# The first stage reordered over the engines, and the routing's first layer as three f16 products instead of f32

## The chip, the cores and the metric

The program runs on one core of a Trainium2 chip. The time is the device time of one execution in microseconds. A core has five engines that run side by side and meet at semaphores: TensorE (PE in the profile; its weight loads are PEld), VectorE (DVE), ScalarE (ACT), GpSimd (POOL) and SyncE (SP), which issues most of the plain DMAs. GpSimd issues the indirect ones, the gathers and scatters.

## What is computed

A graph layer and a mixture-of-experts layer over 6250 nodes of 256 features and 100,000 edges sorted by destination.

```python
feat = layernorm(x)
out_deg = max(segment_sum(1, src), 1)
t1  = feat @ W1
msg = (t1[src] + feat[src] * feat[dst] @ W2) / (sqrt(out_deg[src]) * sqrt(out_deg[dst]))
x  += normalize(leaky_relu(where(in_cnt > 0, t1 + segment_sum(msg, dst), 0) + b))
xf = layernorm(x);  H = gelu(xf @ F1 + b1)            # 256 -> 1024
probs = softmax(H @ Wg + bg);  e = argmax(probs)      # 8 experts
out = x + probs[e] * (H @ Wd[e] + bd[e])
```

F1 stands for the second layer's W1; in the kernel it is `w1`, and the graph layer's matrices are `gnn_w1` and `gnn_w2`.

## The kernel before, in words

Nodes are cut into NT = 49 tiles of 128 rows, edges into NG = 196 groups of 4 x 128. Every engine has its own program, written out in order by hand, and the semaphores between them are set by hand too. There are four stages.

*The front.* `xs` holds all of x in SBUF (in the tile `big`). ScalarE sums each of the 49 tiles (L600), GpSimd turns the sums into negative means (L523, `nmean`, 128x49), ScalarE squares the centred tiles and sums again (L600), takes a root (L613) and centres tiles 0 to 23 (L615), while VectorE centres tiles 24 to 48 (L776). Beside that the out-degrees are counted by a histogram: in 28 turns VectorE compares the low and high digits of the indices with digit patterns in bf16 (L751, two operations a turn, three buffers `bins`), and TensorE adds the products (L1193, 28 a turn). After turn NAT = 12 VectorE casts the edge lists to float (L769), TensorE transposes them (L1186), and after turn 16 VectorE copies the results from PSUM to `src_idx` and `dstf` (`table`, L761 and L762). When all is there, VectorE computes the row scales `gsc` (semaphore `scales`), tests whether any group of edges leaves its window of 64 nodes (L801 to L810), and the table of scaled rows is written as a pair of f16 numbers, high part and remainder, in seven chunks of seven tiles: ScalarE makes the high part of six tiles (L631), VectorE that of the seventh (L817) and all seven remainders (L823); SyncE stores each chunk to `g_scratch` in DRAM (L420) out of three ring slots. GpSimd meanwhile clears the accumulator (L519) and the row of counts (L520).

*The edge loop*, NI = 49 iterations of four groups. GpSimd gathers four times 128 rows of the table per group (L530, 16 gathers an iteration) into four slots; a slot is free again when its segment's products are done. VectorE builds the one-hots (L876), TensorE sums the segments (L1241, L1244), VectorE adds them up (L886, L887). From the third iteration on, one node tile per iteration is finished as well: transposes, the graph layer (L1278), norms (`embedding`, `tile_norm`), and the routing, which is xn transposed in f32 (L1286), times `w1_sb` in f32 (`hidden_bank`, L1293), Gelu (L651), gates (L1254). `tile_norm` also splits the normalized row into an f16 pair (L934, L936), which SyncE stores with x as the token row (L451), and then reloads `xcat` (L446). Wd comes in during the iterations from SEG1 = 5 on; sixteen iterations take its maxima (L977), `set_scales` turns the maxima of Wd, w1 and b1 into powers of two, and sixteen more, 22 to 37, split Wd in place into f16 pairs (L1011, L1012, L1015, all on VectorE).

*Between*: the last tiles, the split of w1 into an f16 pair on GpSimd (L556, L558, L560), then the routing: ranks, slots, one-hots (L1095, L1105, L377).

*The token loop*: 56 blocks of 128 tokens sorted by expert, gathered, multiplied with the f16 pairs of w1 and Wd (three products each: high x high, high x low, low x high; L1396 and L1408), scattered to the output.

Of the kernel before, what the change touches and what calls it, by code (L numbers as in the profile page):

```python
# [31 lines left out]
P = 128  # L32
# [65 lines left out]
def build(nc, x, src, dst, gnn_w1, gnn_w2, gnn_b, w1, b1, wg, bg, wd, bd, out):  # L98
    ctx = ExitStack()
    with ctx:  # L100
# [39 lines left out]
        w1_sb = arena[:, WORK:WORK + KD * HID].rearrange("p (k n) -> p k n", k=KD)  # L140
# [68 lines left out]
        zero_col = sb("zero_col", [P, 1])  # L209
        junk = [xin[:, :], emb[:, :], emb2[:, :], sqj[:, :]]  # L210
# [22 lines left out]
        w1h = acc1[:, EX * D:EX * D + KD * HID].bitcast(F16).rearrange("p (a k n) -> p a k n", a=2, k=KD)  # L233
# [76 lines left out]
        g_hi_dve = sem("g_hi_dve"); g_hi = sem("g_hi"); g_lo = sem("g_lo")  # L310
        g_stored = [sem(f"g_stored{s}") for s in range(3)]; acc_zero = sem("acc_zero")
        zero_set = sem("zero_set"); dve_centred = sem("dve_centred"); digit_set = sem("digit_set")
# [24 lines left out]
        scales_set = sem("scales_set"); wd_max = sem("wd_max"); wd_split = sem("wd_split"); w1_hi = sem("w1_hi")  # L337
# [14 lines left out]
        CT = NT // 2  # L352
        NAT = 12
        STORES = [len(range(q, NT // GC, 3)) for q in range(3)]
# [6 lines left out]
        def edge_loop(eng, body, at_wd1=None):  # L361

            for i in range(SEG1):
                body(i)
            for i in range(SEG1, NI):
                if at_wd1 is not None and i == WD1:
                    at_wd1()
                body(i)

# [12 lines left out]
        def _(sp):  # L382
# [8 lines left out]
            sp.dma_start(xs[0:LASTN, NT - 1, :], x[(NT - 1) * P:N, :]).then_inc(x_in[6], 16)  # L391
            for k, e in enumerate((src, dst)):
# [6 lines left out]
                             e[FULLR * P:NE].rearrange("(p c) -> p c", p=1)).then_inc(edges_in, 16)  # L399

# [9 lines left out]
            for dst_t, src_t in (  # L410
                (gw_sb[:, 0:KD, :], gnn_w1.rearrange("(k p) n -> p k n", p=P)),
                (gw_sb[:, KD:2 * KD, :], gnn_w2.rearrange("(k p) n -> p k n", p=P)),
                (w1_sb[:, :, :], w1.rearrange("(k p) n -> p k n", p=P)),
# [4 lines left out]
            for c in range(7):  # L418
                sp.wait_ge(g_lo, c + 1)
                sp.dma_start(g_dram[GC * c * P:GC * (c + 1) * P, :].rearrange("(t p) d -> p t d", p=P),  # L420
                             gout[:, c % 3, :, :, :].rearrange("p t a d -> p t (a d)")).then_inc(g_stored[c % 3], 16)
# [32 lines left out]
            for i in range(NI):  # L454
                if SEG1 <= i < SEG1 + WI:
# [35 lines left out]
        def _(pool):  # L491
# [4 lines left out]
            pool.memset(nat_i[0][:, NB - 1, :], -1).then_inc(pads_set, 1)  # L496
# [21 lines left out]
            pool.memset(zeros_h[:, :], 0.0).then_inc(consts, 1)  # L518
            pool.memset(zero_a, 0.0).then_inc(acc_zero, 1)  # L519
# [5 lines left out]
            wait_count(pool, flag_ready, 1)  # L525
            for q in range(3):
                wait_count(pool, g_stored[q], STORES[q] * 16)

# [3 lines left out]

            general = pool.value_load(flag_i[0:1, 0:1], min_val=0, max_val=1)
            with pool.If(general != 0):
                with pool.Fori(0, NG) as n:
# [4 lines left out]
                wait_count(pool, slow_sum, NG * NSW + 1)  # L540

# [10 lines left out]
            w1_flat = w1_sb[:, :, :].rearrange("p k n -> p (k n)")  # L552
            w1_parts = w1h.rearrange("p a k n -> p a (k n)")
            wait_count(pool, scales_set, 1)
            w1_scaled = hf.rearrange("p b n -> p (b n)")
            pool.tensor_scalar(w1_scaled, w1_flat, scale[:, 1:2], None, ALU.mult).then_inc(w1_hi, 1)  # L556
            wait_count(pool, w1_hi, 1)
# [175 lines left out]
        def _(dve):  # L733
# [284 lines left out]
            for i in range(WD0):  # L1018
                body(i)
# [431 lines left out]
```

## Time and profile before

| | us |
|---|---|
| median of 3 runs (lowest, highest) | 1621.17 (1619.31, 1621.94) |
| the profiled execution | 1620.23 |
| its span, first to last instruction | 1618.5 |
| first gather of the edge loop begins | 131.94 |
| granted TensorE clock, mean | 0.778 of full speed |

Busy time is given for each engine, overlaps between engines included, so the shares do not add up to one. The chain of waits is followed back from the last instruction, at each step to what released it; its durations add up to the span. In timeline rows the columns are start, duration, engine, line, operation, tile written and tiles read, count, and in brackets how long the engine stood idle before and what ended that.

### The profile page before, as it was taken

To read this page: it belongs to the slowest core of one execution; us is meant where nothing else is said; L and a number is where in the kernel's file an instruction comes from. 1 tells how busy PE (TensorE), PEld (TensorE's weight loads), DVE (VectorE), ACT (ScalarE), POOL (GpSimd) and SP (SyncE) were. 2 spreads that over 40 slices of the span, in tenths; PEclk is the share of its full clock that TensorE was granted. 3 is DMA by queue.
4 is the path that set the end of the run, shared out by engine and by line. 5 is a ranking of instruction groups with operands and counts; after the bars stand their busy time and mean duration, and the time that the engine had idled before them with its cause. 6 is when DMAs were issued, how large, how long until landed. Compare 5 with 4: busy or idle time off the path is not lost.

```text
span 1618.5 us, 34206 instructions
## 1 busy us (share of the span) xinstructions
PE 1111.4 (69%) x12266; PEld 959.8 (59%) x12267; DVE 844.5 (52%) x2080; ACT 619.3 (38%) x1604; POOL 956.2 (59%) x932
## 2 busy tenths in 40 slices
PE   7921366766666677666666666666726888888885
PEld 6921355655555565555555555555625877777775
DVE  9992244444444455555555544444575555555553
ACT  5670033333333333333333333333313555555553
POOL 8305777777777777777777777777431322233321
PEclk9755577677777777767767777777857999999998
DMA  6044445555554444444444444444101222222210
GB/s 193 2 142 138 118 141 153 156 154 158 156 156 151 146 124 126 127 127 128 127 125 128 127 131 130 131 129 128 48 33 40 60 61 57 59 58 58 59 54 21
DMA packets 108442, 176.38 MB, mean 109 GB/s; under 512 B 35886, under 2 KB 71305, under 8 KB 108196
## 3 DMA queue, kind: packets, MB, share of 16 engines
q0 software_dynamic: 44800, 123.90, 26.5%
q1 hardware_dynamic: 63524, 50.93, 10.4%
q8 instruction: 72, 1.18, 0.3%
q14 instruction: 46, 0.38, 0.1%
HBM read 149.02 MB, written 26.61 MB: 109 GB/s over the span
## 4 chain that ended last, share of the span: by engine, by line
POOL 47%; issue 19%; DVE 14%; DMA 8%; PE 6%; ACT 5%; DVEq 1%; POOLq 0%; ACTq 0%
POOL arena L530 46%; DMA arena<-tok_scratch,gring 6%; DVE arena L751 5%; ACT accT L714 4%; PE bkH L1396 3%; DVE arena L823 1%; DMA arena<-g_scratch,src_idx 1%; DVE arena L1141 1%; DVE arena L1158 1%; DVE arena L1153 1%; DVE accT L1105 1%; DVEq L1149 1%; POOL out L578 1%; PE bkL L1383 1%; PE bkE L1278 1%
## 5 line engine op out<-in xcount | busy, mean ns | idle before, releaser
L530 POOL DMA_INDIRECT arena<-g_scratch,src_idx x784 | 770.4, 983 | 314.7 <-issue 312.8
L1241 PE MATMUL bkA<-tile_bufs,arena 128*128 128x64 f16 x3136 | 165.3, 218 | 367.8 <-DMA arena<-g_scratch,src_idx 366.0
L1241 PEld LDWEIGHTS bkA<-tile_bufs,arena 128*128 128x128 f16 x3136 | 145.0, 115 | 412.6 <-DMA arena<-g_scratch,src_idx 366.2
L886 DVE TENSOR_TENSOR accT<-bkA,accT 128x128 f32 x196 | 57.2, 292 | 331.8 <-PE bkA L1244 331.1
L578 POOL DMA_INDIRECT out<-arena,sring x56 | 57.0, 1018 | 248.4 <-DVE arena L1158 179.5
L1293 PE MATMUL bkH<-arena 128*128 128x128 f32 x1536 | 186.7, 281 | 0.0
L1293 PEld LDWEIGHTS bkH<-arena 128*128 128x128 f32 x1536 | 177.7, 194 | 10.1 <-issue 10.0
L1278 PE MATMUL bkE<-arena,tile_bufs 128*128 128x256 f32 x392 | 178.1, 634 | 0.0
L658 ACT ACTIVATE sqj<-emb 128x256 f32<-128x256 f32 x49 | 20.4, 416 | 393.2 <-DVE emb L914 366.7
L1141 DVE TENSOR_SCALAR arena<-accT,scale 128x512 f16<-128x512 f32 x112 | 55.8, 498 | 159.0 <-ACT accT L714 154.1
L1278 PEld LDWEIGHTS bkE<-arena,tile_bufs 128*128 128x128 f32 x392 | 121.3, 325 | 26.1
L651 ACT ACTIVATE arena<-bkH,b_sb 128x128 f32<-128x128 f32 x384 | 104.2, 382 | 0.6
L714 ACT ACTIVATE accT<-bkH,b_sb,inv 128x128 f32<-128x128 f32 x224 | 81.3, 466 | 23.9 <-PE bkH L1396 23.9
L714 ACT ACTIVATE accT<-bkA,b_sb,inv 128x128 f32<-128x128 f32 x224 | 81.1, 468 | 21.8 <-PE bkA L1396 21.8
L876 DVE TENSOR_TENSOR tile_bufs<-iota_f,rel 128x256 f16<-128x256 f32 x197 | 82.9, 421 | 6.8 <-DMA g_scratch<-arena 3.0
L1143 DVE SCALAR_TENSOR_TENSOR arena<-accT,scale,arena 128x512 f16<-128x512 f32 x112 | 84.1, 751 | 4.0
L1396 PE MATMUL bkH<-arena,accT 128*128 128x128 f16 x1344 | 83.4, 224 | 0.0
L667 ACT ACTIVATE arena<-bkL 128x256 f32<-128x256 f32 x49 | 18.9, 385 | 167.3 <-PE bkL L1286 167.3
L1396 PEld LDWEIGHTS bkH<-arena,accT 128*128 128x128 f16 x1344 | 79.7, 101 | 0.0
L1396 PE MATMUL bkA<-arena,accT 128*128 128x128 f16 x1344 | 79.6, 219 | 0.0
L1408 PE MATMUL bkC<-big,arena 128*128 x672 | 78.5, 273 | 0.7 <-DVE arena L1143 0.4
L1408 PE MATMUL bkE<-big,arena 128*128 x672 | 78.6, 273 | 0.2
(245 smaller groups left out, 1870.5 us busy)
## 6 DMA issues: line engine op xcount, KB each, us to landing
arena<-g_scratch,src_idx POOLq DMA_INDIRECT x784
tok_scratch<-tile_bufs SPq DMA_DIRECT2D x49, 256.0 KB, 2.2
big<-wd SPq DMA_DIRECT2D x16, 512.0 KB, 5.1
g_scratch<-arena SPq DMA_DIRECT2D x7, 896.0 KB, 4.0
big<-x SPq DMA_DIRECT2D x6, 1024.0 KB, 12.1
xin<-x SPq DMA_DIRECT2D x48, 128.0 KB
tile_bufs<-x SPq DMA_DIRECT2D x48, 128.0 KB
arena<-w SPq DMA_DIRECT2D x1, 1024.0 KB, 6.4
```

Source lines behind the costliest of these rows:

```text
L530: pool.indirect_dma_start(rows_h[:, s, j * 2 * D:(j + 1) * 2 * D], None, g_dram[:, :], bass.IndirectOffsetOnAxis(index, 0)).then_inc(done, 16)
L578: pool.indirect_dma_start(out[:, :], bass.IndirectOffsetOnAxis(sring[:, s:s + 1], 0), obuf[s], None, bounds_check=N - 1, oob_is_err=False) ...
L651: ins = act.activation(out_t[:, c, :], banks[b][:, (c % 4) * P:(c % 4 + 1) * P], ACT.Gelu, bias=b1_sb[:, c:c + 1])
L714: ins = act.activation(hf[:, s % 2, c * P:(c + 1) * P], hb[:, (c % 4) * P:(c % 4 + 1) * P], ACT.Gelu, bias=b1_sb[:, c:c + 1], scale=inv[:, ...
L751: ins = dve.tensor_tensor(bins[c % HR3][:, at:at + n, :], digit[:, ts].unsqueeze(1).to_broadcast([P, n, HT]), digits[:, at:at + n, :], ALU ...
L876: dve.tensor_tensor(woh[:, slot2, :, :], iota_f[:, 0:WIN].unsqueeze(1).to_broadcast([P, ET, WIN]), rel[:, bass.ds(n * ET, ET)].unsqueeze(2 ...
L1143: dve.scalar_tensor_tensor(lo, hf[:, s % 2, half], scale[:, 3:4], hi, ALU.mult, ALU.subtract)\
L1241: mm(segp[s % 2][:, h, :], rows_h[:, s, at:at + P], woh[:, s % 2, j, :], start=j + a == 0, stop=j + a == ET)
L1278: ins = mm(bkE[:, 0:D], lT[:, q, :], gw_sb[:, q, :], start=q == 0, stop=q == 2 * KD - 1)
L1293: ins = mm(out_bank[:, q * P:(q + 1) * P], w1_sb[:, k, c * P:(c + 1) * P], xT[:, 0, k, :], start=k == 0, stop=k == KD - 1)
L1396: ins = mm((bkH, bkA)[s % 2][b][:, q * P:(q + 1) * P], w1h[:, wpart, k, c * P:(c + 1) * P], xTh[:, s % 2, xpart * KD + k, :], start=n == 0 ...
L1408: ins = mm(bkY[s % 2][:, 0:D], hs[:, s % 2, hpart, c * P:(c + 1) * P], bigh[:, bass.ds(e * (2 * KH * D) + (2 * c + wpart) * D, D)], start= ...
```

## The change

1. *Loads.* The edge lists are loaded behind the first of the six big loads of x instead of behind all. w1 is no longer loaded with the graph layer's matrices but behind the stores of the table, into `big` (`w1_flat`).
2. *Front.* NAT goes from 12 to 3: the edge lists are cast after turn 3 and transposed a turn later. The copies out of PSUM (`table`) go from VectorE to ScalarE, behind the sums and ahead of its wait for `mean_ready`. All 49 tiles are centred on ScalarE. VectorE tests the windows ahead of the degrees and the scales. In the table's chunks GpSimd makes both parts of the seventh tile in three operations, each chunk is stored in two pieces (four and three tiles), and GpSimd reads the flag of the general path before it waits for the stores. Clearing the upper part of the accumulator (ScalarE) comes after the table.
3. *w1 as an f16 pair from the start.* After the loop's first iteration VectorE takes the maxima of w1 and b1 (`set_w1_scale`), ScalarE writes the high part, VectorE after the second iteration the remainder (`split_w1`). GpSimd's three operations at the end of the edge loop go.
4. *Routing in f16.* ScalarE writes the high part of the normalized row (`norm_hi`), VectorE the remainder in the fourth group of the iteration (`norm_low`); TensorE transposes the pair by four products with the f16 identity, ScalarE copies 512 columns instead of 256, and `hidden_bank` adds three f16 products for each of the two halves of x, 48 products a tile, where it made 16 in f32.
5. *Split of Wd.* High part and the copy back go to ScalarE; VectorE keeps the remainder, in four pieces.

```diff
-            for c in range(6):
-                sp.dma_start(xs[:, 8 * c:8 * c + 8, :], ...).then_inc(x_in[c], 16)
+            load_x(0)
             sp.wait_ge(pads_set, 4)
...
+            for c in range(1, 6):
+                load_x(c)
...
-        CT = NT // 2
-        NAT = 12
+        NAT = 3
+        GQ = 4
...
+            pool.wait_ge(hist_prep, 3)
             pool.memset(zero_a, 0.0).then_inc(acc_zero, 1)
             pool.memset(cnt_row[:, :], 0.0).then_inc(acc_zero, 1)
             wait_count(pool, sums_done, 1)
             pool.tensor_scalar(nmean[:, :], ssum[:, :], -1.0 / D, None, ALU.mult).then_inc(mean_ready, 1)
+            pool.wait_ge(scales, 1)
+            pool.wait_ge(centred, 1)
+            for c in range(NT // GC):
+                t = c * GC + GC - 1
+                if c >= 3:
+                    pool.wait_ge(g_stored[c % 3], 32 * (c // 3))
+                pool.tensor_scalar(xs[:, t, :], xs[:, t, :], gsc[:, t:t + 1], None, ALU.mult).then_inc(g_tmp, 1)
+                pool.wait_ge(g_tmp, 2 * c + 1)
+                pool.tensor_copy(gout[:, c % 3, GC - 1, 0, :], xs[:, t, :]).then_inc(g_tmp, 1)
+                pool.wait_ge(g_tmp, 2 * c + 2)
+                pool.tensor_tensor(gout[:, c % 3, GC - 1, 1, :], xs[:, t, :], gout[:, c % 3, GC - 1, 0, :],
+                                   ALU.subtract).then_inc(g_pool, 1)
...
             act.sem_inc(sums_done, 1)
+            for k, (banks, out_t) in enumerate((((bkT, bkE), src_idx), (bkH, dstf))):
+                act.wait_ge(tables_t, k + 1)
+                act.activation(out_t[:, 0:4 * BR], banks[0][:, 0:4 * BR], ACT.Copy)
+                act.activation(out_t[:, 4 * BR:NET], banks[1][:, 0:NET - 4 * BR], ACT.Copy).then_inc(dst_ready, 1)
             act.wait_ge(mean_ready, 1)
...
-            for t in range(CT):
+            for t in range(NT):
                 ins = act.activation(xs[:, t, :], xs[:, t, :], ACT.Identity, bias=nmean[:, t:t + 1])
...
                 if c == NAT:
                     dve.wait_ge(edges_in, 6 * 16)
                     for k in (0, 1):
                         dve.tensor_copy(nat_f[k], nat_i[k]).then_inc(nat_ready, 1)
-                if c == NAT + 4:
-                    table((bkT, bkE), 0, src_idx, 0.0)
-                    table(bkH, 1, dstf, -1.0)
-                    dve.sem_inc(dst_ready, 1)
-            dve.wait_ge(sd_x, 1)
-            for t in range(CT, NT):
-                ins = dve.tensor_scalar(xs[:, t, :], xs[:, t, :], nmean[:, t:t + 1], None, ALU.add)
...
-                for k in range(KD):
-                    ins = tr(bkL[:, k * P:(k + 1) * P], emb2[:, k * P:(k + 1) * P], ident[:, :])
+                for q in range(2 * KD):
+                    ins = mm(bkL[:, q * P:(q + 1) * P], xparts[:, q * P:(q + 1) * P], ident_h[:, :], start=True, stop=True)
...
-                    for k in range(KD):
-                        ins = mm(out_bank[:, q * P:(q + 1) * P], w1_sb[:, k, c * P:(c + 1) * P], xT[:, 0, k, :],
-                                 start=k == 0, stop=k == KD - 1)
+                    for n, (k, wpart, xpart) in enumerate((k, wp, xp) for k in range(KD) for wp, xp in PRODUCTS):
+                        ins = mm(out_bank[:, q * P:(q + 1) * P], w1h[:, wpart, k, c * P:(c + 1) * P],
+                                 xTh[:, 0, xpart * KD + k, :], start=n == 0, stop=n == KD * len(PRODUCTS) - 1)
...
-                wd_own(dve.tensor_scalar(wtmp_h[:, :, 0, :], rows4, scale[:, 0:1], None, ALU.mult))
-                wd_own(dve.scalar_tensor_tensor(wtmp_h[:, :, 1, :], rows4, scale[:, 0:1], wtmp_h[:, :, 0, :], ...))
-                wd_own(dve.tensor_copy(piece, wtmp))
+                dve.wait_ge(wd_hi, q + 1)
+                for c in range(WC):
+                    ins = dve.scalar_tensor_tensor(wtmp_h[:, c, 1, :], wd_rows(q)[:, c, :], scale[:, 0:1], ...)
+                ins.then_inc(wd_lo, 1)
```

## Rows read from the trace of the kernel before

**Rows 1.** The page's first part: span, busy time of each engine.
```profile
span 1618.5 us, 34206 instructions
PE 1111.4 (69%) x12266; PEld 959.8 (59%) x12267; DVE 844.5 (52%) x2080; ACT 619.3 (38%) x1604; POOL 956.2 (59%) x932
```

**Rows 2.** The chain of waits over the whole span, shares by line.
```profile
by line: POOL arena L530 45.9%; issue 19.1%; DMA arena<-tok_scratch,gring 5.8%; DVE arena L751 4.6%; ACT accT L714 4.1%; PE bkH L1396 2.7%; DVE arena L823 1.2%; DMA arena<-g_scratch,src_idx 1.0%; DVE arena L1141 0.8%; DVE arena L1158 0.8%; 
```

**Rows 3.** The chain in order of time, front: start, duration, what.
```profile
57.81 30.00 DVE arena L751 x22
...
122.66 2.87 DVE arena L823 x7
...
125.54 4.52 DMA g_scratch<-arena
...
131.94 1.18 POOL arena L530
```

**Rows 4.** Timeline of GpSimd, front.
```profile
2.40 2.08 POOL L501 MEMSET ident<- 128x128 f32 x1
...
4.88 0.20 POOL L504 MEMSET row<- 128x128 f32 x1
...
17.54 5.63 POOL L520 MEMSET cnt_row<- 1x6656 bf16 x1
29.04 26.83 POOL L523 TENSOR_SCALAR nmean<-ssum 128x49 f32<-128x49 f32 x1 [5.86 <-ACTq L607]
```

**Rows 5.** Timeline of VectorE, 1.5 to 56 us.
```profile
1.52 4.31 DVE L737 CAST accT<-iota_i 128x3584 bf16<-128x3584 int32 x2 [1.39 <-POOL iota_i L494]
...
43.62 1.15 DVE L769 CAST tile_bufs<-tile_bufs 112x896 f32<-112x896 int32 x2
44.69 10.95 DVE L751 TENSOR_TENSOR arena<-big,accT 128x3584 bf16<-128x3584 bf16 x8
55.57 0.61 DVE L761 TENSOR_SCALAR src_idx<-bkT 128x448 int32<-128x448 f32 x1
```

**Rows 6.** Timeline of ScalarE, front.
```profile
55.90 0.52 ACT L600 ACTIVATE emb<-big,nmean 128x256 f32<-128x256 f32 x1 [27.00 <-POOL nmean L523]
...
80.28 1.28 ACT L613 ACT_TABLE_LOAD   x1
...
81.82 9.73 ACT L615 ACTIVATE big<-big,nmean 128x256 f32<-128x256 f32 x24
...
94.66 0.25 ACT L623 ACTIVATE deg<-deg 128x49 f32<-128x49 f32 x1 [0.95 <-DVEq L783]
96.71 7.29 ACT L631 ACTIVATE arena<-big,gsc 128x256 f16<-128x256 f32 x18 [1.81 <-DVEq L794]
```

**Rows 7.** Busy time in two stretches: PE, PEld, DVE, ACT, POOL, clock.
```profile
40.00:60.00 20.00, 18.98 (x190) 18.42 (x189) 19.83 (x20) 4.10 (x17) 15.87 (x1) 0.93 0.01 2
60.00:90.00 30.00, 29.91 (x313) 28.65 (x312) 30.00 (x30) 29.97 (x105) 0.00 (x0) 0.50 0.01 1
```

**Rows 8.** The loop: gathers alone in two windows, all engines in one, two groups of VectorE and one of ScalarE.
```profile
376.90:581.30 204.40, 155.71 (x160) 0.76 0.50 150
581.30:917.40 336.10, 258.06 (x256) 0.73 0.43 126
...
377.00:581.40 204.40, 133.58 (x1495) 114.37 (x1494) 97.24 (x305) 72.86 (x173) 155.65 (x161) 0.76 0.50 150
...
L1011 DVE TENSOR_SCALAR arena<-big,scale 128x1024 f16<-128x1024 f32 x16 | 12.1, 753 | 2.4 <-DVE cnt_row L887 0.3
...
L1015 DVE COPY big<-arena 128x1024 f32<-128x1024 f32 x16 | 11.1, 694 | 2.3
...
L704 ACT ACTIVATE arena<-bkT 128x512 f16<-128x512 f32 x28 | 16.7, 597 | 99.8 <-PE bkT L1383 99.8
```

**Rows 9.** Timelines behind the loop, GpSimd first, then VectorE.
```profile
1151.28 5.43 POOL L556 TENSOR_SCALAR accT<-arena,scale 128x2048 f32<-128x2048 f32 x1 [10.39 <-DVE tile_bufs L902]
...
1152.87 2.40 DVE L924 SCALAR_TENSOR_TENSOR tile_bufs<-emb,rn,tile_bufs 128x256 f32<-128x256 f32 x1
...
1157.06 1.86 DVE L934 TENSOR_SCALAR tile_bufs<-emb 128x256 f16<-128x256 f32 x1
1158.96 4.25 DVE L936 SCALAR_TENSOR_TENSOR tile_bufs<-emb,tile_bufs 128x256 f16<-128x256 f32 x1
...
1169.90 0.48 DVE L924 SCALAR_TENSOR_TENSOR tile_bufs<-emb,rn,tile_bufs 128x256 f32<-128x256 f32 x1 [3.15 <-DMA tile_bufs<-x]
...
1172.18 0.29 DVE L934 TENSOR_SCALAR tile_bufs<-emb 128x256 f16<-128x256 f32 x1
1172.51 0.43 DVE L936 SCALAR_TENSOR_TENSOR tile_bufs<-emb,tile_bufs 128x256 f16<-128x256 f32 x1
```

**Rows 10.** The chain in order of time, behind the loop.
```profile
1163.23 2.00 DMA tok_scratch<-tile_bufs
1165.24 4.56 DMA tile_bufs<-x
```

More of the change, by code:

```diff
@@ L350, in build @@
         block = ctx.enter_context(nc.Block())
-        CT = NT // 2
-        NAT = 12
-        STORES = [len(range(q, NT // GC, 3)) for q in range(3)]
+        NAT = 3
+        STORES = [2 * len(range(q, NT // GC, 3)) for q in range(3)]
+        GQ = 4
         SEG1 = LATE + 3
@@ L540, in _ @@
                 wait_count(pool, slow_sum, NG * NSW + 1)
+            for q in range(3):
+                pool.wait_ge(g_stored[q], STORES[q] * 16)
             for i in range(NI):
@@ L681, in body @@
                 tile_head(t + 1)
+                splits = WD1 <= i < WD1 + WI
+                if splits:
+                    if i == WD1:
+                        act.wait_ge(scales_set, 1)
+                    else:
+                        act.wait_ge(wd_split, i - WD1)
+                    act.activation(wtmp_h[:, :, 0, :], wd_rows(i - WD1), ACT.Copy, scale=scale[:, 0:1])\
+                        .then_inc(wd_hi, 1)
                 tile_norms(t)
+                if splits:
+                    act.wait_ge(wd_lo, i - WD1 + 1)
+                    act.activation(wd_rows(i - WD1).rearrange("p c n -> p (c n)"), wtmp, ACT.Copy).then_inc(wd_split, 1)
                 if begun:
@@ L787, in _ @@
             dve.tensor_copy(base_i[:, :], basef[0:1, :])
+            d, rc = dstf[:, 0:NET], rel[:, 0:NET]
+            own(dve.tensor_tensor(rc.rearrange("p (n j) -> p n j", j=ET), d.rearrange("p (n j) -> p n j", j=ET),
+                                  basef[:, :].unsqueeze(2).to_broadcast([P, NG, ET]), ALU.subtract))
+            own(dve.tensor_scalar(viol, rc, 0.0, None, ALU.is_lt))
+            own(dve.scalar_tensor_tensor(viol2, rc, float(WIN), viol, ALU.is_ge, ALU.add))
+            own(dve.scalar_tensor_tensor(viol, d, 0.0, viol2, ALU.is_ge, ALU.mult))
+            dve.memset(rel[:, NET:NET + ET], -FAR)
+            dve.tensor_tensor(viol2[:, 0:NG], basef[:, :], limf[:, :], ALU.is_lt)
+            own(dve.tensor_reduce(small[:, 0:1], viol, AX.X, ALU.add))
+            own(dve.tensor_reduce(small[:, 1:2], viol2[:, 0:NG], AX.X, ALU.add))
+            dve.tensor_tensor(small[:, 2:3], small[:, 0:1], small[:, 1:2], ALU.add).then_inc(viol_ready, 1)
+            dve.wait_ge(hist_used, HC + 1)
+            own(dve.tensor_scalar(deg[:, :], bkC[:, 0:NT], 1.0, None, ALU.max))
+            dve.sem_inc(deg_read, 1)
             dve.wait_ge(sd_x, 1)
@@ L969, in body @@
                         tile_norm(t)
-                    elif tile and has_gates(t):
-                        take_logits(t - 2)
+                    elif tile:
+                        norm_low(t)
+                        if has_gates(t):
+                            take_logits(t - 2)
                 assert loop_own.k == OWN_EDGE + (OWN_TILE if tile else 0)
@@ L1033, in _ @@
             tile_norm(NT - 2)
+            norm_low(NT - 2)
             embedding(NT - 1, False)
@@ L1037, in _ @@
             tile_norm(NT - 1)
+            norm_low(NT - 1)
             for t in (NT - 2, NT - 1):
```

198 lines of the change are left out of this document (99 added, 99 removed).

## The prediction

> **What bounds the kernel now.** I read the page's totals first: a span of 1618.5 us (the profiled execution took 1620.23 us, 1.7 around the span; the median of three is 1621.17, 0.9 more, which I leave aside), with no engine over 70% busy [rows 1]. So the bound differs by stage, and the chain of waits says where: GpSimd's gathers (L530) are 45.9% of it, then come the feed-forward stage and, with 4.6%, the histogram's comparisons on VectorE [rows 2]. There are three stretches. The front, up to the first gather at 131.94 us, is one chain: VectorE's one-hots to 87.81, seven chunks of the scaled table (3.23 us apart, the last ending at 125.53) and their last store of 4.52 us [rows 3]. The loop then issues 784 gathers back to back, some 1.27 us each; TensorE, VectorE and ScalarE fit beside them. The last stretch, from 1231 us on, is the token loop, whose instructions the change keeps. A microsecond in the front or between loop and token loop counts in full; one on PE, ACT or DVE inside the loop counts only if GpSimd feels it.
>
> One row of the front decides the case. GpSimd's nmean, a 128x49 multiplication, arrives at 29.04 us and ends at 55.87: 26.83 us for next to nothing [rows 4]. All through it VectorE runs two-source bf16 comparisons and two casts without a break, and the multiplication ends 0.30 us after VectorE turns to L761, which reads PSUM [rows 5]. ScalarE waits 27.00 us for it [rows 6]. So GpSimd is shut out of its read while VectorE streams, and the table copies of turn 16 let it in.
>
> **The front after the change.** The edge tables' copies leave VectorE for ScalarE, and the integer-to-float casts come after turn 3. From turn 4 to the end of turn 27 nothing but comparisons is left on VectorE. ScalarE's sums still end near 30 us (28.9 to 33: five x loads now queue behind the edge lists), so nmean arrives again inside the stream, and now it has to wait for the end of it.
> 1. End of the stream. Before, 87.81; the break for the tables, 55.57 to 57.81, goes (-2.2): 85.6. The casts now start nine turns earlier, 43.62 - 9 x 2.727 = 19.1 us [rows 3, 5], while GpSimd fills cnt_row, 17.54 to 23.17 [rows 4]. The rows show the reverse case: the identity's memset took 2.08 us beside a VectorE cast, its equal 0.20 after it [rows 4, 5]. So the cost lies between 0 and 4.0 us (23.17 - 19.1); I take 4.0, since those two kinds of instruction did exclude each other: 89.6 us.
> The Trainium skill (SBUF — State Buffer, section "Who interferes with whom") says that whichever of the two issues first keeps the shared pair for the whole instruction; by it this term is 4.0 us, without it anything from nothing. That GpSimd's memset can hold up a cast no row here shows.
> 2. nmean ends 0.4 later: 90.0. Squares, table load and root took 81.82 - 55.90 = 25.9 [rows 6]: 115.9.
> 3. Centring: all 49 tiles on ScalarE now, where it had 24 in 9.73 us and VectorE the rest in parallel [rows 6]: 49 x 0.405 = 19.9, so 135.8.
> 4. Degree root and the four small VectorE operations to the scales: 94.66 to 96.7, 2.0 [rows 6]: 137.8, against 96.7. The violation test, 5 to 6 us on VectorE after the scales before, is now done in VectorE's idle time and is off the path.
> 5. Seven chunks. VectorE and ScalarE have six tiles each, at 0.41 us both (2.87 / 7 and 7.29 / 18) [rows 3, 6], 2.5 a chunk. GpSimd has the seventh in three operations; its nearest row is 5.43 us for 2048 columns [rows 9], 0.68 for 256, so up to 2.0 a chunk. If all overlaps the pitch is 2.5; if the two exclude each other throughout, 4.5. VectorE's second source stands in SBUF here as in the one-hots, so I expect some exclusion: 3.4. With 0.9 to begin and a last store of three tiles instead of seven (1.9 to 4.52, I take 2.5) this is 27.2, between 20.9 and 36.9: 165.0.
> 6. First gather: 1.9 us after the last landing before, 0.3 to 1.9 now that the flag is read ahead of the stores' wait; 0.8 taken: 165.8, against 131.94. **Front: +33.9.**
>
> **The loop.** In the sixteen iterations that split Wd, 336.10 us, an iteration takes 21.01; in the ten before them, 204.40 us, 20.44 [rows 8]. The excess, 0.57 x 16 = 9.1 us, lies in the gathers' own time (1.008 against 0.973 us each) and in iterations that hold the VectorE instructions L1011 (753 ns) and L1015 (694 ns) [rows 8]. Both move to ScalarE; the third, with two sources, stays as four pieces. Bounds 0 and -10; I take -9. All else in the loop costs nothing while the gathers cover it: W1's load, maximum, scale and split in turns 0 to 2 hold VectorE and TensorE up for some 5 us twice (2048 columns reduced, then eight 256-wide pieces at about 0.45); a gather waits only for the segment three slots back, one slot being 5.1 us. The hidden layer changes from 16 f32 products to 48 f16 ones of 128 columns, the copy of x doubles in width, ScalarE gets one more 256-wide operation per tile: the slack of these engines is a third of the time or more (TensorE 133.58 busy of 204.40) [rows 8]. If the cover were gone, the added ScalarE work alone would be 0.6 x 49, some 29 us (0.4 for a 256-wide operation, and 0.2 for the copy, 0.597 at 512 columns [rows 8]).
>
> **After the loop.** GpSimd's W1 split starts at 1151.28 and VectorE's operations beside it stretch: L924 2.40, L934 1.86, L936 4.25 us [rows 9]. The same three take 0.48, 0.29 and 0.43 for the next tile [rows 9], so 7.3 us go, on the path, since store (2.00) and reload (4.56) of the last tile's row follow them [rows 10]. The new way to the last tile's logits goes through norm_hi (ScalarE), norm_low (VectorE) and wider copies, where the transposes began at once: three operations near 0.43, +1.3. **After the loop: -6.0.**
>
> The sum: 1620.2 + 33.9 - 9 - 6 = 1639.1 us, 1.1% slower.
>
> **Rivals.** (A) The forecast, with its parts at their bounds: without the cast's wait 1635; with pitch 2.5 as well, 1629; with pitch 4.5 and Wd's split giving back nothing, 1656. Chance 0.82.
>
> (B) nmean gets in early, the result is faster. The mechanism: TensorE falls behind at the edge tables' transposes, VectorE has to wait for a bins buffer, and GpSimd slips into that gap. It decides from the point at which a gap opens after nmean is ready (about 31 us) and well before 60. For it: the transposes now come at turn 4, right ahead of nmean; at the lower clock of 0.50 TensorE was 29.91 busy of 30.00 us in the same loop [rows 7], so it has little to catch up with. Against it: the same 14 transposes before opened no gap, and the mean clock was 0.93 there [rows 7]. Its time: mean and variances end near 60 and centring near 80, both ahead of the stream's end at 85.6 to 89.6; then the violation test and small work that took 96.7 to 103.3 before, 6.6, and 2.0 more to the scales, 96; plus 27.2 and 0.8, first gather at 124, -8. With -15 from loop and tail: **1597**, range 1588 to 1606. Chance 0.15.
> The lock rule of the page named above would let GpSimd in at any gap, so by it B needs one gap only; the row agrees in so far as one break at 55.57 was enough.
>
> (C) The two cancel: nmean gets in late in the stream (a gap at turn 20, where TensorE takes the broadcast of the bases), some 18 us before its end. Then the front costs +16 and the rest gives 15 back: 1621, within 0.2%. Chance 0.03.
>
> (D) The scaled table becomes GpSimd's: nmean as in A, and GpSimd's three operations are shut out until VectorE stands at a ring slot not yet stored, so that stores queue behind the first missing half. For it: the two-source operations come at the same 0.41 as ScalarE's output, leaving no gap. It is A with the pitch near 4.5: 1647. It is inside A's chance, a quarter of it.
>
> **How the numbers follow.** The likeliest is A, 1639. Its own range is 1625 to 1652: down by the cast (4), the pitch (6) and rest (4), up by the pitch (8) and Wd's split (5); both extremes at once are unlikely. That holds nearly all of A's 0.82, so it is the range given; B lies outside as the 2 in 10 left out. About 0.2% (3.2 us) is what a measurement of this kernel can tell from no change. Faster 0.15 (B), same 0.03 (C), slower 0.82.
>
> **What would show it.** nmean's instruction on GpSimd: 55 to 60 us long and ending within 1 us of the last comparison (A), or under 20 (B). VectorE's casts after turn 3: starting or ending at 23.2, not 19.1. ScalarE's first square at about 90, the scales at about 138, the first gather at about 166. The gathers of the split iterations at 0.97 to 0.98 us instead of 1.008. L924 of tile 47 under 0.6 us. I would be wrong if any gap in VectorE's stream between 31 and 85 us lets GpSimd in, or if the loop's iterations grow beyond 20.5 us because ScalarE's longer order delays what frees the gather slots.

## The result and the profile after

The changed kernel has two times. Its first four executions took 1592.33, 1597.52, 1634.78 and 1636.04 us (median 1616.15), seven more later 1592.79, 1596.20, 1596.37, 1629.09, 1630.70, 1634.09 and 1634.57; nothing lies between 1598 and 1629. The comparison with the kernel before (median 1620.97) leaves the long ones out and gives a ratio of 0.984 (interval 0.981 to 0.9871), 1.6% less time; the same for the second series is 0.9838, 0.9811 to 0.9865. The long ones lie 0.4 to 0.9% above the kernel before. TensorE's granted clock does not tell the groups apart: 0.744 to 0.802 in the short ones, 0.738 to 0.804 in the long ones. Forecast were 1639 us as the likeliest (0.82) and 1597 as a rival (0.15). Since two groups so far apart need a cause, the experiments look for it before anything else.

The profiled execution took 1597.52 us. The page's first part, as in [rows 1]:

```profile
span 1595.8 us, 35970 instructions
...
PE 1074.1 (67%) x13150; PEld 924.8 (58%) x13151; DVE 799.4 (50%) x2016; ACT 731.4 (46%) x1715; POOL 922.3 (58%) x950
```

The chain of waits in the front, which answers to [rows 3] (L790 are the comparisons, L800 the casts):

```profile
19.23 4.93 DVE tile_bufs L800 x2
24.17 65.30 DVE arena L790 x48
...
97.60 0.24 DVE nb L829
...
120.26 3.81 DMA g_scratch<-arena
...
124.85 1.38 POOL arena L555
```

The stream of comparisons ends at 89.47, the scales are there at 97.5, the last half store lands at 124.07, the first gather begins at 124.85, 7.1 us earlier than before.

The timeline of GpSimd, against [rows 4]: clearing the count row, nmean, the first three operations of the table's seventh tile.

```profile
17.52 5.63 POOL L536 MEMSET cnt_row<- 1x6656 bf16 x1
35.93 1.27 POOL L539 TENSOR_SCALAR nmean<-ssum 128x49 f32<-128x49 f32 x1 [12.78 <-ACTq L626]
97.60 0.95 POOL L547 TENSOR_SCALAR big<-big,gsc 128x256 f32<-128x256 f32 x1 [60.40 <-DVEq L828]
98.62 0.63 POOL L549 CAST arena<-big 128x256 f16<-128x256 f32 x1
99.33 0.72 POOL L551 TENSOR_TENSOR arena<-big,arena 128x256 f16<-128x256 f32 x1
```

nmean is the surprise: 1.27 us instead of 26.83, though VectorE's stream is as dense as before. The engines' busy time (PE, PEld, DVE, ACT, POOL, clock), first for the stretch in which nmean ran and then for those of [rows 7], shows VectorE busy 10.00 of 10 and 49.97 of 50 us, so no gap let nmean in:

```profile
30.00:40.00 10.00, 10.00 (x99) 9.98 (x98) 10.00 (x8) 9.88 (x45) 1.27 (x1) 1.00 0.19 28
...
40.00:60.00 20.00, 20.00 (x221) 20.00 (x219) 20.00 (x16) 20.00 (x82) 0.00 (x0) 1.00 0.01 2
60.00:90.00 30.00, 30.00 (x322) 29.64 (x320) 29.97 (x25) 23.15 (x59) 0.00 (x0) 1.00 0.01 2
```

The loop, gathers alone, answering to [rows 8]: iterations 22 to 37 and the ten behind them.

```profile
571.45:898.66 327.21, 249.21 (x256) 0.73 0.44 130
898.66:1100.20 201.54, 152.81 (x160) 0.70 0.45 132
```

Three groups of the loop (busy time, mean ns of one, idle time before):

```profile
L673 ACT ACTIVATE arena<-bkH,b_sb,inv 128x128 f32<-128x128 f32 x384 | 139.6, 470 | 0.6
L1329 PE MATMUL bkH<-arena 128*128 128x128 f16 x2304 | 138.7, 221 | 0.0
...
L1044 DVE SCALAR_TENSOR_TENSOR arena<-big,scale,arena 128x256 f16<-128x256 f32 x64 | 26.8, 480 | 2.4
```

Behind the loop, in the chain's order, against [rows 9, 10]:

```profile
1127.73 3.73 PE bkE L1314 x8
...
1138.41 2.01 DMA tok_scratch<-tile_bufs
1140.44 4.75 DMA tile_bufs<-x
...
1150.83 5.72 ACT arena L673 x16
...
1158.28 0.18 DVE logits L962
```

The whole span divides like this (each figure is read off the trace: start of the first gather; from there to the end of the 784th, with iterations 22 to 37 apart; to the first gather of tokens; to the end). "Late" and "ScalarE" are two of the experiments below, each by its one profile.

| us | before | changed, short | changed, long | late | ScalarE |
|---|---|---|---|---|---|
| nmean ends | 55.87 | 37.20 | 89.86 | 89.97 | 36.34 |
| first gather | 131.94 | 124.85 | 164.32 | 164.41 | 124.65 |
| loop | 1008.96 | 995.45 | 991.31 | 989.61 | 993.80 |
| of it iterations 22 to 37 | 336.08 | 327.21 | 325.56 | 323.75 | 327.67 |
| between | 87.35 | 86.01 | 84.95 | 84.94 | 86.60 |
| token loop | 390.26 | 389.49 | 386.80 | 387.42 | 388.80 |

### The profile page after: what moved, and what is told of

The parts are those of the page before. It is cut to its first block, busy times and chain, and to the rows that moved or that the text cites. A ratio compares the mean times of both kernels' runs of the same rounds, so it can differ in the third digit from the quotient of the medians.

```text
span 1595.8 us, 35970 instructions
## 1 busy us (share of the span) xinstructions
PE 1074.1 (67%) x13150; PEld 924.8 (58%) x13151; DVE 799.4 (50%) x2016; ACT 731.4 (46%) x1715; POOL 922.3 (58%) x950
## 3 DMA queue, kind: packets, MB, share of 16 engines
q0 software_dynamic: 44800, 123.90, 27.2%
## 4 chain that ended last, share of the span: by engine, by line
POOL 45%; issue 19%; DVE 13%; DMA 9%; PE 8%; ACT 5%; DVEq 1%; POOLq 0%; ACTq 0%
POOL arena L555 44%; DMA arena<-tok_scratch,gring 6%; DVE arena L790 5%; ACT accT L752 4%; PE bkH L1438 3%; DMA arena<-g_scratch,src_idx 3%; PE bkE L1314 1%; DVE arena L841 1%; DVE arena L1176 1%; DVE arena L1193 1%; DVE arena L1188 1%; PE bkA L1277 1%; DVE accT L1140 1%; DVEq L1184 1%; POOL out L597 1%
## 5 line engine op out<-in xcount | busy, mean ns | idle before, releaser
L555 POOL DMA_INDIRECT arena<-g_scratch,src_idx x784 | 756.9, 965 | 246.2 <-issue 235.2
L1277 PE MATMUL bkA<-tile_bufs,arena 128*128 128x64 f16 x3136 | 171.2, 222 | 389.3 <-DMA arena<-g_scratch,src_idx 380.9
L1314 PE MATMUL bkE<-arena,tile_bufs 128*128 128x256 f32 x392 | 173.1, 619 | 0.0
L673 ACT ACTIVATE arena<-bkH,b_sb,inv 128x128 f32<-128x128 f32 x384 | 139.6, 470 | 0.6
L1329 PE MATMUL bkH<-arena 128*128 128x128 f16 x2304 | 138.7, 221 | 0.0
L1329 PEld LDWEIGHTS bkH<-arena 128*128 128x128 f16 x2304 | 130.7, 99 | 9.7 <-issue 9.7
L1314 PEld LDWEIGHTS bkE<-arena,tile_bufs 128*128 128x128 f32 x392 | 120.3, 322 | 26.4
L1438 PE MATMUL bkH<-arena 128*128 128x128 f16 x1344 | 83.1, 224 | 0.0
L1438 PE MATMUL bkA<-arena 128*128 128x128 f16 x1344 | 79.6, 219 | 0.0
L1438 PEld LDWEIGHTS bkH<-arena 128*128 128x128 f16 x1344 | 79.4, 101 | 0.1
L1229 PE MATMUL bkC<-arena 128*128 128x49 bf16 x784 | 73.2, 271 | 7.4 <-DVE arena L790 7.4
```

The costliest lines, as they stand in the source:

```text
L555: pool.indirect_dma_start(rows_h[:, s, j * 2 * D:(j + 1) * 2 * D], None, g_dram[:, :], bass.IndirectOffsetOnAxis(index, 0)).then_inc(done, 16)
L673: ins = act.activation(out_t[:, c, :], banks[b][:, (c % 4) * P:(c % 4 + 1) * P], ACT.Gelu, bias=b1_sb[:, c:c + 1], scale=inv[:, 0:1])
L1229: ins = mm(bkC[:, 0:NHI], bins[c % HR3][:, 0:NLO, t], bins[c % HR3][:, NLO:NLO + NHI, t], start=False, stop=False, skip_group_check=True)
L1277: mm(segp[s % 2][:, h, :], rows_h[:, s, at:at + P], woh[:, s % 2, j, :], start=j + a == 0, stop=j + a == ET)
L1314: ins = mm(bkE[:, 0:D], lT[:, q, :], gw_sb[:, q, :], start=q == 0, stop=q == 2 * KD - 1)
L1329: ins = mm(out_bank[:, q * P:(q + 1) * P], w1h[:, wpart, k, c * P:(c + 1) * P], xTh[:, 0, xpart * KD + k, :], start=n == 0, stop=n == KD * ...
```

## The experiments

**The same kernel again.** 

> The changed kernel once more, unchanged. Theory L (a lock between VectorE's stream of two-source comparisons and GpSimd's small read, and whether nmean slips in between two of them differs from execution to execution): the times fall into two groups with nothing between, 1592 to 1598 and 1633 to 1638 us, and the profiled execution has an nmean of under 2 us or of about 50 us, the first gather at 125 or at 165. Rival T (nothing to do with nmean; the chip or its clock is disturbed): times spread without two groups, or the long ones with nmean short.

Two groups, and this time the profiled execution is one of the long ones (1629.09 us). GpSimd's timeline:

```profile
36.10 53.76 POOL L539 TENSOR_SCALAR nmean<-ssum 128x49 f32<-128x49 f32 x1 [12.92 <-ACTq L626]
137.06 0.95 POOL L547 TENSOR_SCALAR big<-big,gsc 128x256 f32<-128x256 f32 x1 [47.21 <-DVEq L828]
```

VectorE's, with the end of the stream:

```profile
32.27 57.19 DVE L790 TENSOR_TENSOR arena<-big,accT 128x3584 bf16<-128x3584 bf16 x42
89.38 0.25 DVE L804 CAST limf<-lim_i 128x196 f32<-128x196 int32 x1
89.55 0.35 DVE L806 COPY basef<-bkL 128x196 f32<-128x196 f32 x1
```

nmean arrives 0.17 us later than in the short execution and then stands for 53.76 us. It ends 0.31 us behind the start of the copy L806, which reads PSUM; the cast L804 ahead of it, which reads SBUF, did not let it in. The scales come at 137.06 instead of 97.60, the first gather at 164.32 instead of 124.85, 39.5 us later. The rest of the execution was 7.9 us shorter, which no run explains, so that the spans differ by 31.6. The groups are theory L's, two of the long times (1629.09 and 1630.70) a little under its 1633.

**nmean forced behind the stream.** 

> GpSimd also waits for the last of the 28 turns of comparisons before nmean, so nmean always comes after the stream. Theory L: every execution takes what the long group of the changed kernel takes, 1633 to 1638 us, with the scales at about 137 us and the first gather near 165. Rival T: the long group had another cause, so this kernel is somewhere else, or is itself split in two groups 40 us apart.

```diff
             wait_count(pool, sums_done, 1)
+            pool.wait_ge(hist_oh, HC)
```

1628.13, 1630.84, 1637.51 and 1645.88 us, ratio 1.0095 (1.0059 to 1.0131), first gather 164.41. One lies within the long group's 1629 to 1636, one 1 us below, one 1.5 and one 10 us above; none is short. A late nmean is enough to make the long times, and the first gather comes when it comes in the long execution (164.32). The profile also shows what nmean takes once the comparisons are over:

```profile
89.61 0.36 POOL L540 TENSOR_SCALAR nmean<-ssum 128x49 f32<-128x49 f32 x1 [66.47 <-DVE arena L791]
```

**nmean on ScalarE.** 

> nmean is computed on ScalarE, right behind its own sums; GpSimd reads nothing of SBUF during the stream. Theory L: one group only, 1591 to 1598 us, first gather at 124 to 125. Rival T: two groups as before, since nothing disturbed is touched.

```diff
-            wait_count(pool, sums_done, 1)
-            pool.tensor_scalar(nmean[:, :], ssum[:, :], -1.0 / D, None, ALU.mult).then_inc(mean_ready, 1)
...
-            act.sem_inc(sums_done, 1)
+            act.activation(nmean[:, :], ssum[:, :], ACT.Copy, scale=-1.0 / D).then_inc(mean_ready, 1)
```

1590.64 to 1598.32 us, one group; ratio 0.9834 (0.9807 to 0.9861), first gather 124.65. Later kernels with the same edit (three below, 11 executions) had no long time either.

**A break in the stream after turn 10.** 

> nmean stays on GpSimd; the four copies of the edge tables go back to VectorE, after turn 10, where they read PSUM and make a break in the stream at about 43 us. Theory L: nmean ends at the latest 0.3 us after the break begins, as it did in the kernel before, so one group: 1594 to 1601 us, the stream's end 2.2 us later than 89.4. Rival T: two groups 40 us apart. If only the transposes' place or the engine of the copies mattered, and not the break, the long time could remain.

```diff
-            for k, (banks, out_t) in enumerate((((bkT, bkE), src_idx), (bkH, dstf))):
-                act.wait_ge(tables_t, k + 1)
-                act.activation(out_t[:, 0:4 * BR], banks[0][:, 0:4 * BR], ACT.Copy)
-                act.activation(out_t[:, 4 * BR:NET], banks[1][:, 0:NET - 4 * BR], ACT.Copy).then_inc(dst_ready, 1)
...
+                if c == 10:
+                    for k, (banks, out_t) in enumerate((((bkT, bkE), src_idx), (bkH, dstf))):
+                        dve.wait_ge(tables_t, k + 1)
+                        dve.tensor_copy(out_t[:, 0:4 * BR], banks[0][:, 0:4 * BR])
+                        own(dve.tensor_copy(out_t[:, 4 * BR:NET], banks[1][:, 0:NET - 4 * BR]))
+                        dve.sem_inc(dst_ready, 1)
```

1595.00 to 1598.57 us, one group, ratio 0.9846 (0.9824 to 0.9868), first gather 127.08. The profiled execution had let nmean in at once (35.97 to 37.20), so it doesn't show the break at work; the four times alone speak for it, and [rows 5, 6] show such a break ending the wait in the kernel before. With 5 short of 11 in the changed kernel, four short ones in a row would come by chance about once in 23 series. The edit also takes the copies off ScalarE, and no run separates that from the break.

**Seven arrivals.** What lets nmean in early? In the two profiled executions where it got in, it arrived 0.97 and 1.00 us into a long comparison (2.01 us; a turn is a long and a short one of 0.86). I made it arrive elsewhere, by a semaphore and by clearing a scratch row first.

> nmean stays on GpSimd but waits for the end of the 12th turn's second comparison, so that it arrives about 0.1 us into the next long comparison (2.01 us). So far nmean got in when it came 0.97 and 1.00 us into a long one and not when it came 1.11 or 1.73 us into it. Theory P (what counts is where in the long comparison it arrives; early enough, it goes in ahead of the short one): it gets in at every execution, nmean about 2.2 us, time 1595 to 1603 us (nmean at 47 instead of 37 us is hidden). Rival Q (chance at each of the boundaries, or the distance to the stream's begin): mixed times.

> The same, but behind the wait GpSimd first clears a scratch row of 1400 bf16 (about 1.2 us by the 5.63 us of 6656), so that nmean arrives about 1.3 us into the long comparison. Theory P: never in, every execution in the long group, 1626 to 1638 us, nmean ending within 1 us of the stream's end at 89.4. Rival Q: mixed times, as often short as in the kernel with the early arrival.

> nmean waits for the end of the long comparison of turn 12, so it arrives about 0.1 us into the short one (0.86 us). Theory P: less is left of the short one than the roughly 0.9 us by which the latest successful arrival preceded a boundary, so it loses this one, and what has lost once has not got in at any later boundary of the stream so far: 1626 to 1638 us in every execution. If it is in at the next boundary (long to short, 2.8 us later), then losing once is not for good, and 1595 to 1603.

> As the two with a delayed arrival, but 870 elements cleared, so that nmean arrives 0.95 to 1.0 us into the long comparison, where the two profiled executions that let it in had it. None of nine executions with an arrival at 0.1 to 0.3, 1.4 us, or in the short comparison got in. Theory R (only an arrival that meets the boundary itself is let in, a request that is already pending is not): some or all of these executions are in the short group, 1592 to 1600. Rival S (the arrival time plays no part, something else differs when the sums' end releases it, such as ScalarE's copies): all at 1632 to 1638.

> nmean behind 930 cleared elements: arrival about 1.06 us into the long comparison. Theory R (a narrow window of arrival): one of the three delays, 700, 800 or 930, has executions in the short group, 1592 to 1600 us. Rival S (the arrival's place plays no part): all three wholly in the long group, 1632 to 1642, like 870 and 1400 elements before.

> nmean behind 800 cleared elements: arrival about 0.94 us into the long comparison. Theory R: one of the three delays has executions in the short group. Rival S: all in the long group.

> nmean behind 700 cleared elements: arrival about 0.85 us into the long comparison. Theory R: one of the three delays has executions in the short group. Rival S: all in the long group.

```diff
             wait_count(pool, sums_done, 1)
+            pool.wait_ge(hist_oh, 12)
+            pool.memset(dly[:, :], 0.0)     # 700, 800, 870, 930 or 1400 elements; none for the earliest
```

For the short comparison the wait is for a semaphore that the long one of turn 12 sets.

| arrival into the comparison, us | executions | times, us |
|---|---|---|
| long, 0.27 | 3 | 1632.64 to 1639.07 |
| long, 0.86 (700) | 5 | 1632.39 to 1641.69 |
| long, 0.94 (800) | 5 | 1631.10 to 1637.98 |
| long, 1.01 (870) | 4 | 1635.46 to 1641.45 |
| long, 1.06 (930) | 4 | 1629.65 to 1638.46 |
| long, 1.44 (1400) | 3 | 1634.62 to 1636.13 |
| short, 0.27 | 3 | 1632.54 to 1634.95 |

All 27 are long, and in each profile nmean stands to the end of the stream, as here in the first:

```profile
46.15 43.70 POOL L540 TENSOR_SCALAR nmean<-ssum 128x49 f32<-128x49 f32 x1 [22.96 <-DVE arena L791]
```

Theory P fell with the first kernel: arriving early in the long comparison doesn't help. Theory R found no window either. In every profile of a kernel that has nmean on GpSimd beside the stream, it got in at the first boundary after its arrival or at none of the many that followed. In both cases it ended 0.22 to 0.23 us behind the end of the last VectorE instruction that had kept it out: a comparison at 36.98 in the two early ones, a comparison or a cast right ahead of a PSUM read in the nine others. What decides at that boundary stays open: arrivals at turn 12 behind a semaphore of VectorE or behind a memset never won, those released by ScalarE's sums at turn 8 won 5 of 11 times (and the profiled one of the kernel with the break won as well). Place in the stream and kind of release changed together in the seven, so neither is ruled out.

**The kernel before with nmean on ScalarE.** 

> The kernel before, with nmean on ScalarE behind the sums, nothing else. The wait of 27 us goes. If the break for the edge tables (55.57 us) had only kept the wait from costing anything, as the front is set by VectorE's stream to 87.81 and what follows: 1619 to 1624 us, no difference over 0.3%, ScalarE's squares done near 56 instead of 80 us and its centring too. If the wait did cost: up to 10 us faster.

The edit is the one above. Nine executions took 1622.71 to 1633.67 us, ratio 1.0036 (1.0019 to 1.0053), mostly above the 1619 to 1624 expected, and the profiled one, the longest of them, shows why it is no clean test. VectorE prepares the indices (L740, L742), GpSimd clears the accumulator (L519) and the counts (L520):

```profile
7.55 9.57 DVE L740 TENSOR_SCALAR big<-big 128x784 int32<-128x784 int32 x1
17.16 5.97 DVE L742 CAST big<-big 128x784 bf16<-128x784 int32 x1
```

```profile
7.15 9.55 POOL L519 MEMSET accT<- 128x10834 f32 x1
16.64 6.06 POOL L520 MEMSET cnt_row<- 1x6656 bf16 x1
```

In the kernel before the same two preparations take 0.64 and 0.57 us, and the clearing begins 0.1 us behind the last of them, at 8.33. Here GpSimd was 1.2 us ahead and began first; each preparation then lasted as long as the clearing beside it, and the stream began at 23.16 instead of 8.26, the first gather at 146.82 instead of 131.94. Only one of the nine was profiled; how many met this collision is not shown. The change's `pool.wait_ge(hist_prep, 3)` rules just this out.

**The same with that wait.** 

> The kernel before with nmean on ScalarE, and GpSimd's clearing of the accumulator ordered behind VectorE's four preparations of the indices, as in the change (in the first try it began 1.2 us earlier, and two preparations took 9.5 and 6.0 us beside it). If the wait of 27 us for nmean cost nothing, since the break at turn 16 ended it in time: 1618 to 1623 us, first gather at 131 to 132. If it cost something: first gather earlier than 131 and as much less time.

```diff
-            own(dve.tensor_copy(hist_hi, hist_i))
+            dve.tensor_copy(hist_hi, hist_i).then_inc(hist_prep, 1)
+            dve.wait_ge(hist_prep, 3)
...
+            pool.wait_ge(hist_prep, 3)
             pool.memset(zero_a, 0.0).then_inc(acc_zero, 1)
```

Nine executions, 1615.21 to 1623.23 us, ratio 0.9968 (0.9949 to 0.9986); nmean at 30.24 to 30.49, the first gather at 132.30. So 25 us less waiting did not bring the first gather forward (131.94 before), as expected. Most of the times lie below the 1618 to 1623 expected; that 0.3% lies elsewhere (token loop 386.31 us here, 390.26 in the profile before, and loop 1006.74 against 1008.96) and has no cause that I can name.

**Clearing the count row after the casts.** 

> The changed kernel with nmean on ScalarE, and GpSimd clears the count row only after VectorE's two casts of the edge lists, so that neither of the small pieces of GpSimd meets one that excludes it. In the traces so far the first cast began at 19.15 us and both ended only at 24.1, the clearing having run until 23.15. If the two exclude each other: casts 1.15 us, the stream's end at 85.5 instead of 89.4, first gather at 120.5 to 121, time 3.5 to 4 us under nmean on ScalarE alone, 1589 to 1594. If the casts waited for the edge lists' DMA instead: no change.

```diff
             pool.memset(zero_a, 0.0).then_inc(acc_zero, 1)
+            pool.wait_ge(nat_ready, 2)
             pool.memset(cnt_row[:, :], 0.0).then_inc(acc_zero, 1)
```

VectorE's casts, and the clearing, which now runs beside two-source comparisons and takes the same 5.63 us:

```profile
19.15 1.16 DVE L799 CAST tile_bufs<-tile_bufs 112x896 f32<-112x896 int32 x2
```

```profile
20.36 5.63 POOL L537 MEMSET cnt_row<- 1x6656 bf16 x1 [2.74 <-DVE tile_bufs L799]
```

The chain's rest of the stream (ends at 85.56 instead of 89.47):

```profile
20.30 65.26 DVE arena L789 x48
```

The first gather comes at 120.82, 3.8 us earlier than with nmean on ScalarE alone (124.65). The time is 1587.79 to 1597.30 us, median 1595.92, mostly above the 1589 to 1594 expected, ratio 0.9827 (0.9799 to 0.9855) against 0.9834: the gain of the front is in the trace, and in the total it is smaller than the spread of the loop and the token loop. Whether this version is faster than nmean on ScalarE alone can't be told from the times.

**Wd's split back on VectorE.** 

> nmean on ScalarE, and the split of Wd back on VectorE in three operations. The forecast gave the move 9.1 us. By it the sixteen iterations 22 to 37 take 21.0 us instead of 20.45, in all 336 against 327, and the time is 9 us over nmean on ScalarE, 1600 to 1607. If the gathers became shorter for another reason (they did outside these iterations too, by 0.14 us an iteration), less than 4.

```diff
-                    act.activation(wtmp_h[:, :, 0, :], wd_rows(i - WD1), ACT.Copy, scale=scale[:, 0:1])\
-                        .then_inc(wd_hi, 1)
...
-                    act.activation(wd_rows(i - WD1).rearrange("p c n -> p (c n)"), wtmp, ACT.Copy).then_inc(wd_split, 1)
...
+                dve.tensor_scalar(wtmp_h[:, :, 0, :], wd_rows(q), scale[:, 0:1], None, ALU.mult).then_inc(wd_hi, 1)
...
-                for c in range(WC):
-                    ins = dve.scalar_tensor_tensor(wtmp_h[:, c, 1, :], wd_rows(q)[:, c, :], scale[:, 0:1], ...)
-                ins.then_inc(wd_lo, 1)
+                dve.scalar_tensor_tensor(wtmp_h[:, :, 1, :], wd_rows(q), scale[:, 0:1], wtmp_h[:, :, 0, :], ...)
...
+                dve.tensor_copy(wd_rows(q).rearrange("p c n -> p (c n)"), wtmp).then_inc(wd_split, 1)
```

Its groups and, from the trace, the stretch of iterations 22 to 37: 333.92 us against 327.67 with nmean on ScalarE alone.

```profile
L1031 DVE TENSOR_SCALAR arena<-big,scale 128x1024 f16<-128x1024 f32 x16 | 12.0, 753 | 2.4 <-DVE cnt_row L893 0.3
...
L1036 DVE COPY big<-arena 128x1024 f32<-128x1024 f32 x16 | 11.1, 693 | 0.6
```

The time is 1600.39 to 1605.94 us, ratio 0.9877 (0.9849 to 0.9904). Going back is worth 6.3 us in its stretch and 7.9 in the loop, less than the 9.1 forecast but within its bounds. The edit also joins the four pieces of the remainder into one instruction again, so the 6.3 us are those of the two moved instructions and of the pieces together.

**Gelu without the scale operand.** 

> nmean on ScalarE, and the Gelu of the routing without its scale operand. It leaves out the scaling of the hidden layer, so the routing and the result are others than the reference's. In the changed kernel that activation takes 470 ns against 382 before, and the stretch from the last reload to the last logits 13.0 us against 10.3. If the scale operand is the reason: 380 ns again, 16 of them on the path, 1.4 us off that stretch; nothing in the loop, where they are hidden.

```diff
                     ins = act.activation(out_t[:, c, :], banks[b][:, (c % 4) * P:(c % 4 + 1) * P], ACT.Gelu,
-                                         bias=b1_sb[:, c:c + 1], scale=inv[:, 0:1])
+                                         bias=b1_sb[:, c:c + 1])
```

```profile
L671 ACT ACTIVATE arena<-bkH,b_sb 128x128 f32<-128x128 f32 x384 | 104.2, 383 | 0.6
```

383 ns against 470: the operand is the reason for the longer activation. The Trainium skill (ScalarE: Activation LUTs, "What ACT_TABLE_LOAD costs") gives some 93 ns for each such operand; the 87 here agree. But the stretch from the last reload's landing to the last logits is 13.2 us (1142.69 to 1155.85), not shorter than the 13.3 of the changed kernel. In this execution the chain goes through the 48 products of the last tile:

```profile
1147.38 5.10 PE bkA L1327 x48
```

They were slow here: TensorE's mean granted clock was 0.53 between 1147.4 and 1152.5, and the 48 products were busy for 5.10 us. In the profile of the changed kernel (second row) they were busy for 2.8 us, at a clock of 1.00 from 1148.5 to 1155, and were not on the chain.

```profile
1147.40:1152.50 5.10, 5.10 (x52) 5.00 (x56) 0.00 (x0) 4.33 (x13) 0.00 (x0) 0.53 0.59 214
...
1148.50:1155.00 6.50, 4.02 (x70) 3.43 (x70) 0.29 (x1) 6.05 (x15) 0.00 (x0) 1.00 0.57 204
```

So this one profile does not test whether 16 shorter activations would take 1.4 us off the path. The times are 1591.80 to 1599.23 us, no difference.

## Why the prediction was wrong

**The end of the stream** was right: 89.6 forecast, 89.47 measured. The casts stood from 19.16 to 24.17, beside the clearing that ended at 23.15, and without it they took 1.16 us and the stream ended 3.9 us earlier. The Trainium skill's rule that whoever issues first keeps the pair for the whole instruction (SBUF — State Buffer, "Who interferes with whom") had given this term 4.0; the trace agrees. The row that the term leaned on besides says less than was read from it: the clearing of 0.20 us began at 4.88, when the second of the two L737 casts was still running (to 5.83) [rows 4, 5]. So it stood beside a cast too, only not beside the first.

**nmean** is the step that failed: "nmean arrives again inside the stream, and now it has to wait for the end of it". I took one trace, in which it had lost at every boundary for 26.83 us, for a rule without exception, and allowed an early entry only through a gap that TensorE would open (rival B). No gap opened, and nmean got in between two overlapping comparisons in 5 of 11 executions. So the forecast's 0.82 and 0.15 were put on two outcomes as if the kernel had one of them; it has both, and each has about half of the executions. In the long ones everything after nmean followed the working: squares from 90, scales at 137.1 (forecast 137.8), first gather at 164.3 (165.8), 1629 to 1636 us (1639). The short ones have B's number, first gather 124.85 (124) and 1592 to 1598 us (1597), but not its mechanism, and that the number fits is partly luck: B put the stream's end in the middle between 85.6 and 89.6, and with the 89.6 of A its sum would have been 126 and 1599; and its -15 for loop and tail was met (-14.9) only because the loop gave 4.5 us more and the stretch behind it 4.7 less than forecast. The time compared is that of the short ones, so the sign was wrong. The arrival itself, expected at 29 to 33 us, was at 35.93: ScalarE waited 1.3 us longer for the first load of x and 5.6 us for the second, which now lies behind the edge lists. The stream hid that.

**The table's stage** came out right in sum, scales to last landing 26.6 us against 27.2, from two terms that were off in opposite directions. VectorE's chunks came 3.15 us apart (forecast 3.4), and the last store took 3.81 (forecast 2.5). GpSimd's three operations took 2.2 to 2.6 us a chunk (bound 2.0).

**Loop**: -9 forecast, -13.5 measured (1008.96 to 995.45). Of the sixteen iterations' 8.9 us the experiment gives the moved instructions, with the pieces, 6.3. The other 33 iterations became 4.6 us shorter, which I had not seen; single gathers are 965 ns instead of 983, and no run says which removed instruction that is. The loops of the kernels in the table that split Wd on ScalarE lie between 989.61 and 995.45 us, so single microseconds say little here. The added work on ScalarE and TensorE did not lengthen the loop, as argued.

**After the loop**: -6.0 forecast, -1.3 measured (-2.4 in the long execution). The 7.3 us of GpSimd's W1 split are there: from L909 to the stored row it was 14.0 us and is 6.9. Two terms eat them. The way to the last logits grew by 2.7 (10.6 to 13.3), not 1.3. I had left out Gelu's scale operand: its 16 activations took 5.72 us where they had taken 4.24. And at the loop's end the products of L1278, which took 1.94 us for the same tile before, took 3.73 (L1314). TensorE's mean granted clock is the sixth figure behind the stretch's length, 1.00 before (first row) and 0.56 after:

```profile
1142.00:1150.00 8.00, 6.64 (x72) 5.48 (x71) 4.66 (x17) 4.99 (x13) 0.00 (x0) 1.00 0.26 66
```

```profile
1122.00:1132.00 10.00, 8.09 (x44) 6.57 (x44) 3.11 (x12) 6.36 (x14) 0.00 (x0) 0.56 0.13 44
```

From the end of the gathers to the start of the last but one tile's embedding it is 3.0 us more in all (8.3 to 11.3). Why the clock was lower there no run says.

## What to carry to other kernels

A small GpSimd instruction that reads SBUF, beside an unbroken stream of two-source VectorE instructions, took 1.3 us here or waited for the rest of the stream, in one and the same kernel. Look how long such an instruction stands in the trace before moving what used to end its wait, and run the kernel often enough to see two groups. Where the instruction is on the critical path, give it to the engine that made its input: on ScalarE nmean took 0.25 us and the long times were gone in 15 executions. An accidental break can carry a kernel's timing, and an edit that makes the stream denser can remove it without a word in the diff.

## What the runs showed of the hardware

- VectorE's back-to-back comparisons, which read two tiles of SBUF, can keep a GpSimd instruction that reads SBUF out across the boundaries between them: 53.76 us over 39 comparisons, 26.83 over 19 in the kernel before. Behind the stream the same instruction took 0.36 us. In the nine profiles in which it stood that long it ended 0.30 to 0.31 us behind the start of a VectorE instruction that reads PSUM.
- Where nmean got in, it was at the first boundary after its arrival (two profiles); where it did not, at none of the next 19 to 39 (nine profiles).
- A clearing by GpSimd, which reads nothing, runs beside two-source comparisons at no cost to them: 48 comparisons took 65.26 us with it beside the first ones and 65.30 without. But it and a cast or integer operation of VectorE held each other up, in either order. VectorE second: 9.57 and 5.97 us instead of 0.64 and 0.57, and 5.01 us for two casts instead of 1.16. GpSimd second: in the kernel before, the clearing of `ident` from 2.40 took 2.08 us and ended 0.14 behind the first L737 cast (4.34), where 128x128 otherwise take 0.20 [rows 4, 5]. Not every cast does this: beside the second L737 cast (4.27 to 5.83) such a clearing took 0.20.
- ScalarE's activation of 128 columns takes 383 ns with a constant scale and 470 with a scale read from SBUF.
